# A graph network's source histogram with one-hots of eleven columns, and a last edge row loaded in two pieces

## What was changed

The last partition's row of each edge array is loaded by two DMAs, 1552 words and one word, instead of one of 1553 words; the wait counts eleven DMAs instead of eight. The one-hots of the source histogram hold eleven columns (`HC` = 11) instead of six, so the step at which TensorE reads them is 22 bytes; a loop turn handles two groups of eleven columns, and there are 76 turns (152 groups, the last one padding). The keys `hist_hi` and `hist_lo` lie packed, eleven to a group, without the padding column.

```diff
-HC = SG[0][1]
+HC = SU
+HT = (ST + 1) // 2
...
-        take("head", name, ST * HC, BF16)
+        take("head", name, HT * HC, F32)
...
-        hist_hi, hist_lo = (space[k].rearrange("p (t c) -> p t c", t=ST) for k in ("hist_hi", "hist_lo"))
+        hist_hi, hist_lo = (space[k].bitcast(BF16).rearrange("p (t c) -> p t c", c=HC) for k in ("hist_hi", "hist_lo"))
...
-                    sp.dma_start(to[P - 1:P, 0:EL], of[(P - 1) * EC:E].rearrange("(p c) -> p c", p=1)).then_inc(edges_in.handle, 16)
+                    for a, b in ((0, EL - EL % 16), (EL - EL % 16, EL)):
+                        sp.dma_start(to[P - 1:P, a:b], of[(P - 1) * EC + a:(P - 1) * EC + b].rearrange("(p c) -> p c", p=1)).then_inc(edges_in.handle, 16)
...
-                    dve.memset(padded[:, :, SU:], -1.0)
+                    dve.memset(padded[:, ST:, :], -1.0)
...
-                dve.wait_ge(edges_in.handle, edges_in.at(128))
+                dve.wait_ge(edges_in.handle, edges_in.at(11 * 16))
...
-                dve.tensor_copy(hist_hi[:, :, 0:SU], bits[:, :].rearrange("p (t c) -> p t c", c=SU))
+                dve.tensor_copy(hist_hi[:, 0:ST, :], bits[:, :].rearrange("p (t c) -> p t c", c=SU))
...
                     for g in range(2):
+                        n = t * 2 + g
                         if not first:
-                            dve.wait_ge(pair_used.handle, pair_used.at(t * 2 + g - 1))
+                            dve.wait_ge(pair_used.handle, pair_used.at(n - 1))
                         for hot, key, size in ((hist_hot_hi, hist_hi, NB), (hist_hot_lo, hist_lo, P)):
-                            ins = dve.tensor_tensor(hot[g][:, :, :], key[:, bass.ds(t, 1), g * HC:(g + 1) * HC].to_broadcast([P, size, HC]),
+                            ins = dve.tensor_tensor(hot[g][:, :, :], key[:, bass.ds(n, 1), :].to_broadcast([P, size, HC]),
                                                     iota_cols[:, 0:size, :], ALU.is_equal)
...
-                turns(dve, ST, body)
+                turns(dve, HT, body)
...
-                    for g, (_, n) in enumerate(SG):
+                    for g in range(2):
                         pe.wait_ge(pair_set.handle, pair_set.at(t * 2 + g + 1))
-                        for j in range(n):
+                        for j in range(HC):
                             ins = pe.matmul(bank[0][0:NB, 0:P], hist_hot_hi[g][:, :, j], hist_hot_lo[g][:, :, j],
                                             start=first and g == 0 and j == 0, stop=True, skip_group_check=True)
...
-                turns(pe, ST, body)
+                turns(pe, HT, body)
```

More of the change, by code:

```diff
@@ L524, in _ @@
                 links.link(dve.tensor_scalar(bits[:, :], ends["src"][:, :], 127, None, ALU.bitwise_and))
-                dve.tensor_copy(hist_lo[:, :, 0:SU], bits[:, :].rearrange("p (t c) -> p t c", c=SU))
+                dve.tensor_copy(hist_lo[:, 0:ST, :], bits[:, :].rearrange("p (t c) -> p t c", c=SU))
                 links.link(dve.tensor_copy(lane_src[:, :], bits[:, :]))
@@ L571, in body @@
                         ins.then_inc(pair_used.handle, 1)
-                turns(pe, ST, body)
+                turns(pe, HT, body)
         hist_scope.close()
         chain.phase_over(23)
-        pair_set.phase_over(2 * ST)
-        pair_used.phase_over(2 * ST)
+        pair_set.phase_over(2 * HT)
+        pair_used.phase_over(2 * HT)
         def use_src_counts():
```

## The program it belongs to

```python
loop = jnp.arange(N, dtype=src.dtype)
s = jnp.concatenate([src, loop])
ones = jnp.ones(s.shape[0], jnp.float32)
out_deg = jnp.maximum(jax.ops.segment_sum(ones, s, num_segments=N), 1.0)
norm_src = (out_deg ** (-0.5))[:, None]
h = h * norm_src
m = jax.ops.segment_sum(h[s], d, num_segments=N)
m = m * norm_dst
```

## Where the time went without the edit

| what | value |
|---|---|
| median of 3 executions | 13317.04 us (13312.29 to 13320.02) |
| profiled execution, its own time | 13312.84 us |
| span of the profile | 13310.7 us |
| VectorE's wait for the edge loads (L520) | 95.45 us, ends at 129.58 us |
| histogram, first one-hot to the counts' first use | 156.05 to 528.31 us |
| TensorE / VectorE busy in 156 to 529 us | 328.48 / 270.29 us of 373 us |
| granted TensorE clock in 156 to 529 us | 1.00 |

### Its profile

How to read it: one execution, slowest core, us unless ns; L and a number is a source line. 1 busy time by engine, 2 the same in 40 slices (tenths; PEclk the granted TensorE clock), 3 DMA queues, 4 the chain that set the end, 5 groups by cost and what they waited for, 6 DMA issues and landing times. The chain is left out here.

```text
span 13310.7 us, 290803 instructions
## 1 busy us (share of the span) xinstructions
PE 9935.7 (75%) x54305; PEld 6371.3 (48%) x54306; DVE 9002.8 (68%) x35800; ACT 4339.4 (33%) x15653; POOL 8536.2 (64%) x8833
## 2 busy tenths in 40 slices
PE   4645555558888898688888855777777588888887
PEld 4423333334444444444444424555555366666666
DVE  5566666666666666666666666777777677777777
ACT  0000000014444444333333312333333156666653
POOL 0067777766777777377777734777777177777750
PEclk9955555559999999799999976888988588888889
DMA  0133333322233233122222211222223234444430
GB/s 22 39 94 80 80 80 80 80 78 81 78 78 78 78 78 76 39 52 52 52 52 52 52 37 41 54 54 54 54 54 52 43 102 108 108 108 107 108 78 19
DMA packets 622431, 903.90 MB, mean 68 GB/s; under 512 B 309405, under 2 KB 448957, under 8 KB 622132
## 3 DMA queue, kind: packets, MB, share of 16 engines
q0 software_dynamic: 367040, 816.32, 24.5%
q1 hardware_dynamic: 255348, 87.11, 2.6%
HBM read 845.50 MB, written 59.83 MB: 68 GB/s over the span
## 5 line engine op out<-in xcount | busy, mean ns | idle before, releaser
L1397 DVE TENSOR_TENSOR sums<-sums,bank 128x128 f32 (+3 forms) x8800 | 2768.0, 315 | 2737.1 <-PE bank L1275 2505.4
L1184 POOL DMA_INDIRECT conv_got<-rows_conv,conv_record x3520 | 3398.2, 965 | 1285.7 <-issue 949.6
L1275 PE MATMUL bank<-conv_got,conv_hot 128*128 128x128 bf16 (+1 forms) x10560 | 1452.2, 261 | 995.2 <-issue 545.7
L1184 POOL DMA_INDIRECT cos_got<-rows_cos,cos_record x1760 | 1666.3, 947 | 813.6 <-issue 498.2
L1184 POOL DMA_INDIRECT msg_got<-rows_msg,msg_record x1760 | 1733.2, 985 | 672.4 <-issue 527.2
L1184 POOL DMA_INDIRECT gat_got<-rows_gat,gat_record x1760 | 1676.2, 952 | 543.0 <-issue 425.4
L1275 PEld LDWEIGHTS bank<-conv_got,conv_hot 128*128 128x128 bf16 x10560 | 770.5, 110 | 1823.3 <-issue 875.6
L1275 PE MATMUL bank<-gat_got,gat_hot 128*128 128x260 f32 x3520 | 1355.4, 472 | 37.5 <-DVE gat_got L1386 6.7
L1248 PE MATMUL bank<-sums,cos_hotT 128*128 x3520 | 948.6, 356 | 385.1 <-ACT cos_hotT L1438 268.6
L1275 PE MATMUL bank<-msg_got,msg_hot 128*128 128x128 f32 x3520 | 850.8, 324 | 303.5 <-DMA msg_got<-rows_msg,msg_record 223.7
L1460 ACT ACTIVATE gat_got<-gat_got 128x64 f32<-128x64 f32 x3520 | 1024.6, 341 | 0.0
(11 more groups left out here) (351 smaller groups left out, 20511.5 us busy)
## 6 DMA issues: line engine op xcount, KB each, us to landing
conv_got<-rows_conv,conv_record POOLq DMA_INDIRECT x3520
msg_got<-rows_msg,msg_record POOLq DMA_INDIRECT x1760
cos_got<-rows_cos,cos_record POOLq DMA_INDIRECT x1760
gat_got<-rows_gat,gat_record POOLq DMA_INDIRECT x1760
rows_gat<-gat_rows_rows SPq DMA_DIRECT2D x98, 130.0 KB, 2.0
rows_conv<-first_part SPq DMA_DIRECT2D x14, 672.0 KB, 4.4
conv_record<-records_dst SPq DMA_DIRECT2D x440, 16.0 KB
rows_cos<-cos_rows_rows SPq DMA_DIRECT2D x98, 65.0 KB, 1.9
```

The lines of the kernel that those rows point to most:

```text
L1184: pool.indirect_dma_start(out=got[:, s, 0:width], out_offset=None, in_=rows, in_offset=bass.IndirectOffsetOnAxis(ap=record[s // HU][:, s % ...
L1275: ins = pe.matmul(bank[banks[s % len(banks)]][:, 0:right.shape[-1]], left, right, start=i == 0, stop=i == split - 1, skip_group_check=spli ...
L1397: dve.tensor_tensor(row, row, bank[banks[s % len(banks)]][:, 0:row.shape[-1]].unsqueeze(1), ALU.add).then_inc(added.handle, 1)
```

## Measured

Run time stayed within half a per cent, up by 0.15%.

The changed kernel takes 13335.36 us (median; 13330.2 to 13340.15), the kernel before in the same comparison 13315.9 us: a ratio of 1.0015, 95% interval 1.0008 to 1.0021. It is slower, by 11 to 28 us.

What follows compares the result with a forecast made beforehand. The first 530 us were taken as serial, every gain or loss reaching the end: edge wait 0, histogram -39 us with TensorE setting the pace, keys 1 or 2 us, giving 13278 us; 8 chances in 10 between 13268 and 13382 us.

Steps and rivals of the forecast that it cites:

- the term 152 x 2.18 = 332 us: Source histogram: with eleven columns in two buffers TensorE never waits, 332 us against 151 x 2.45 = 371 us, or -39 us.
- the main case: Source histogram: the 22-byte step costs nothing, kernel 13278 us, held somewhat likelier than either rival; faster by over 0.2% with 0.46.
- the rival: Histogram: TensorE's reads cost by their step, 2.9 us a group, 441 us in all, kernel 13385 us; slower overall 0.35.
- The loads: Edge loads: wait stays at 129.58 us, set by 127-row loads on one engine; splitting single rows gives term 0.
- VectorE: Histogram one-hots: VectorE needs some 1.45 us a group, so TensorE, at 2.17 us, is never waited on.
- a second rival: Histogram: VectorE at one element a cycle on rows of eleven, about 2.75 us a group, 418 us, kernel 13363 us; called weaker.
- The keys: Histogram keys: packing them gives another 1 or 2 us.

## Afterwards

### Why the prediction was wrong

**The main cause.** The kernel is slower because TensorE reads the one-hots at a step of 22 bytes instead of 12. A matmul of 128 such columns takes 0.235 us instead of 0.173 us, measured by matmuls of that shape at each step with VectorE idle. With eleven-column groups kept and only the step put back to 12 bytes, the histogram took 320.6 us instead of 395.5 us. Before the change it took 372.3 us. So the change is a gain of 51.6 us from groups of eleven at the old step, as that run built them, and a loss of 74.9 us from the step that the larger group brought with it: 23.2 us slower in this stage.

**The step that failed.** The forecast, 13278 us, rested on TensorE needing 2.18 us for eleven matmuls before and after, with only the wait between the engines going away. The wait did go: TensorE was busy for 393.5 us of the stage's 395.5 us. But eleven matmuls took 2.59 us, so the term 152 x 2.18 = 332 us measured 395.5 us. That reads cost by their step was named as the strongest way to a slower kernel, and it should have been the forecast: the trace showed 98 columns loaded at 12 bytes in 0.17 us against 128 dense ones in 0.11 us. A step already so costly at 12 bytes was no ground to expect 22 bytes for free. (The 0.17 us pointed the right way, but was the pace of the moving columns: with these dense, 98 weights at 12 bytes took 0.135 us.) The measured time lies inside the stated range, 13268 to 13382 us, but no case of the prediction gives it: it falls between the main case and the rival, as the gain and the loss nearly cancel.

**The rival was mis-sized.** This rival, reads that cost a third more at 22 bytes than at 12, is what happened. It was priced as 2.9 us a group, 441 us in all; measured, 2.59 us and 395.5 us. Its factor was right: a third more by the count of 16-byte lines, 0.235 / 0.173 = 1.36 measured. Its base was not: 2.17 us for eleven matmuls is the busy time of a row, which runs to the modelled end of the last one, and a matmul there lasts 361 ns on average while the next ones have long begun. The group in the trace before, 156 to 529 us:

```profile
L569 PE MATMUL bank<-hist_hot_lo,hist_hot_hi 128*98 128x128 bf16 x1661 | 328.5, 361 | 176.6 <-DVE hist_hot_lo L554 176.6
```

Eleven starts of 0.173 us are 1.90 us, so the turn of 2.45 us held 0.55 us of waiting between the engines, not 0.28 us. In that trace the starts inside a group mostly lie 0.171 to 0.176 us apart. By its rows alone the sum was within reach: (2.17 - 0.361) / 10 is 0.181 us a matmul, a third more 0.241 us, and 1672 of them 403 us against 372 us, slower by 31 us.

**The loads were right.** The wait for the edges was expected to stay, as one DMA engine carried rows of 6.6 KB all that time, and the single rows that the change split are 3 of 384. It ended at 129.97 us after 129.58 us. The issuing queue meanwhile stood 14 to 32 us at each single row, which waited behind such a load; the last in the trace before:

```profile
76.73 31.17 SPq L461 DMA_DIRECT2D sums<-in_edge_weight_dram  x1
```

With the 127-row loads cut into 112 and 15 rows as the only further edit, the wait fell from 96.5 to 9.3 us, and the kernel to 0.9948 of the kernel before the change.

**VectorE was right in the main.** Some 1.45 us a group was expected of it, and never to set the pace; a second rival had it slowed by rows of eleven to about 2.75 us. Its two operations on 1078 and 1408 elements took 0.77 and 0.94 us, 1.62 us a group from the first start to the last end, and from one to the other about 0.5 ns an element ((0.94 - 0.77) us / 330), as at rows of six; that rival fell. The Trainium skill, Vector Engine (DVE) Microarchitecture Reference, section 5.1, says that with two sources a pair may span rows of odd length, and the trace agrees.

**The keys were right.** Packing them took the two copies from 1.89 to 1.03 us each, 1.7 us; with the edge wait ending 0.4 us later, the histogram starts 1.3 us earlier. One of the copies before:

```profile
130.64 1.89 DVE L521 CAST sums<-sums 128x1661 bf16<-128x1661 int32 x1
```

**The clock was not it.** Matmuls at 22 bytes took the same at both levels, 19 of them in 4 us at 1.00 and at 0.50, and those at 12 bytes 0.173 us where it averaged 0.70 and at 0.50. The fastest histogram, with the step put back, ran at 0.50. Nor is the 1.00 that the profile reads for this stage of the kernel before a sound reading: the first clock record of that trace stands at 617 us, and all that lies ahead of it reads 1.00. The same eight matmuls of 440 columns follow the histogram in both kernels (shortest, median and longest in ns), and the clock reads in their stretches:

```profile
L613 PE MATMUL bank<-begun,ones x8: 893/937/937, 531.9 to 537.0; 98*1 98x440 f32 x8
531.90:537.90 6.00, 5.97 (x8) 0.84 (x8) 0.31 (x2) 0.00 (x0) 0.00 (x0) 1.00 0.00 0
...
L616 PE MATMUL bank<-begun,ones x8: 533/937/937, 553.9 to 558.8; 98*1 98x440 f32 x8
553.80:558.70 4.90, 4.84 (x7) 0.84 (x8) 0.34 (x3) 0.00 (x0) 0.00 (x0) 0.50 0.00 0
558.80:559.50 0.70, 0.58 (x2) 0.00 (x0) 0.00 (x1) 0.00 (x0) 0.00 (x0) 1.00 0.00 0
```

In the kernel after most take 937 ns at 0.50, and the last, begun when the clock reads 1.00, takes 533 ns. In the kernel before none is shorter than 893 ns, so the clock was at 0.50, the 1.2 GHz level, there too, 4 us behind the histogram. What it was inside that histogram its strided matmuls cannot show, as their time does not depend on it.

### What to carry to other kernels

When columns are laid innermost so that one instruction builds many of them, the other engine's step grows with the group; price its reads at the new step before counting the waits saved. Take an engine's rate from start to start, not from the busy time of a row with a few pipelined instructions. Before two clock readings are compared, set beside them a matmul that stands in both traces and whose time follows the clock. A slow DMA is found by its share of sixteen engines: at 6.3%, look at the outermost size of the load that carries the bytes, not at the small one that the issuing queue stands at.

### What the runs showed of the hardware

The price of 128 strided moving columns was flat from 16 bytes on (0.229 us at 16 bytes, 0.234 us at 32) and proportional from 4 to 16 bytes (0.057, 0.118, 0.173 and 0.229 us at 4, 8, 12 and 16). At 12 and at 22 bytes it did not move with the granted clock; 4 and 8 bytes were seen at 1.00 alone. The weights have a price of their own, which hides behind the other: with dense moving columns, 98 weights at 22 bytes took 0.167 us (7.99 us / 48), at 12 bytes 0.135 us.

The granted clock did not rise in 393 us of matmuls back to back at 22 bytes: it read 0.50, the 1.2 GHz level, throughout. Over 240 dense matmuls in 14.5 us it rose to 1.00, the 2.4 GHz level (0.92 on average), and fell back to 0.50 in the strided ones that followed. Dense matmuls follow it: 21 lie in 2 us at 0.50 and 39 at 1.00. Where a trace holds no clock record yet, the profile reads 1.00: in the kernel before it does so up to 617 us, also from 30 to 157 us with TensorE idle, and the matmuls of 937 ns behind its histogram contradict it.
